# Column attention: three of four chunks of the denominator added on GpSimd, with the product, the key parts and the lower queries moved

**Trace summary.** How to read it: one execution, slowest core, us unless ns; L and a number is a source line. 1 busy time by engine, 2 the same in 40 slices (tenths; PEclk the granted TensorE clock), 3 DMA queues, 4 the chain that set the end, 5 groups by cost and what they waited for, 6 DMA issues and landing times. The chain is left out here.

```text
span 1900.1 us, 28517 instructions
## 1 busy us (share of the span) xinstructions
PE 1750.7 (92%) x9574; PEld 1291.3 (68%) x9574; DVE 1234.3 (65%) x2515; ACT 810.2 (43%) x1484; POOL 731.0 (38%) x512
## 2 busy tenths in 40 slices
PE   4999999999996999999999428999999999999996
PEld 2555555545445888888888326888888878888885
DVE  7677677677546877877877575675555555555553
ACT  3777776767673334334334202333232333333331
POOL 6456665656551111111212003243435343535342
PEclk9999999999998999999999658999999999999998
DMA  6666656565522212212212212243433343424341
GB/s 174 158 159 166 155 149 165 153 159 148 149 71 79 67 56 77 88 55 77 83 61 78 94 40 90 90 132 108 132 116 122 101 125 97 127 95 128 96 110 23
DMA packets 137808, 206.77 MB, mean 109 GB/s; under 512 B 40408, under 2 KB 40408, under 8 KB 137696
## 3 DMA queue, kind: packets, MB, share of 16 engines
q1 hardware_dynamic: 108944, 161.82, 28.3%
q0 software_dynamic: 7808, 18.36, 4.7%
q10 hardware_dynamic: 20944, 25.14, 4.6%
HBM read 120.61 MB, written 33.80 MB: 81 GB/s over the span
## 5 line engine op out<-in xcount | busy, mean ns | idle before, releaser
L571 DVE TENSOR_REDUCE maxima<-ps_s 128x1 fp32r<-128x512 f32 x512 | 321.4, 682 | 149.4 <-PE ps_s L667 148.6
L1691 POOL TENSOR_TENSOR w_lo<-w_raw,w_hi 128x512 fp32r<-128x512 f32 x128 | 222.5, 1738 | 421.6 <-ACT w_hi L1684 413.8
L447 ACT ACTIVATE probs<-ps_st 128x512 f32<-128x512 f32 x512 | 269.9, 602 | 77.0 <-PE ps_st L675 74.1
L1849 ACT ACTIVATE hidden<-ps_h 128x512 f32<-128x512 f32 x128 | 76.7, 599 | 457.3 <-PE ps_h L1971 457.3
L667 PE MATMUL ps_s<-k_stack,q_stack 96*128 96x512 f32 x512 | 246.9, 488 | 24.7 <-DMA q_stack<-q_nat 13.1
L1899 DVE CAST hidden_hi<-hidden 128x512 fp32r<-128x512 f32 x128 | 56.8, 444 | 299.4 <-ACT hidden L1849 150.6
L667 PEld LDWEIGHTS ps_s<-k_stack,q_stack 96*128 96x128 f32 x512 | 158.2, 309 | 122.8 <-DVE maxima L571 65.7
L1698 DVE TENSOR_TENSOR w_lo<-w_raw,w_hi 128x512 fp32r<-128x512 f32 x128 | 217.0, 1696 | 0.0
L675 PE MATMUL ps_st<-q_stack,k_stack 97*128 97x512 f32 x512 | 206.5, 406 | 7.6 <-ACT probs L447 6.9
L1971 PE MATMUL ps_h<-rows_t_hi,w_hi 128*128 128x512 f32 x512 | 205.6, 401 | 2.0 <-DVE rows_t_lo L1877 1.4
L1971 PE MATMUL ps_h<-rows_t_lo,w_hi 128*128 128x512 f32 x512 | 203.0, 397 | 0.0
(11 more groups left out here) (255 smaller groups left out, 3392.1 us busy)
## 6 DMA issues: line engine op xcount, KB each, us to landing
w_raw<-in_L_ffn_W SPq DMA_DIRECT2D x64, 1024.0 KB, 7.5
k_stack<-k_nat SPq DMA_DIRECT2D x128, 128.0 KB, 2.8
q_stack<-q_nat SPq DMA_DIRECT2D x120, 128.0 KB, 2.6
ctx_nat<-in_ctx SPq DMA_DIRECT2D x32, 256.0 KB, 3.1
k_stack<-k_nat SPq DMA_DIRECT2D x128, 64.0 KB, 3.2
memt_d<-v_nat SPq DMA_DIRECT2D x32, 256.0 KB, 2.4
raw_up<-memt_d SPq DMA_DIRECT2D x16, 512.0 KB, 3.5
mem_raw<-in_ctx SPq DMA_DIRECT2D x16, 512.0 KB, 5.3
```

The costliest lines, as they stand in the source:

```text
L447: nc.scalar.activation(probs[:, (NT * t + k) % CHUNKS, h, :], ps_st[n % RING][:], ACT.Exp, scale=SCALE).then_inc(ring_read, 1)
L571: nc.vector.tensor_reduce(maxima[:, h, j:j + 1], ps_s[n % RING][:], AX, ALU.max).then_inc(reduced, 1)
L1691: self.nc.gpsimd.tensor_tensor(self.w1[1][:, r], self.raw(t)[0], self.w1[0][:, r], ALU.subtract).then_inc(self.w1_lo_done, 1)
L1849: nc.scalar.activation(hidden[:, t % 2, :], ps_h[:, t % 2, :], ACT.Gelu).then_inc(gelu_done, 1)
```

**Old kernel.**

- time, median of 3 runs: 1905.21 us (1901.96 to 1905.56)
- the profiled execution: time: 1901.87 us
- its span: 1900.1 us
- busy in the span: PE, DVE, ACT, POOL: 92%, 65%, 43%, 38%
- the first v copy to the last one of the attention: 12.7 to 553.5 us
- busy from 104 to 146 us of 42.0: PE, DVE, ACT, POOL: 40.80, 29.79, 29.34, 24.51 us
- granted TensorE clock, span: 0.964

**Computes.**

```python
def _L0_xattn_ref(q, k, v):
    qh = q.reshape(b * h, d // h, m)
    kh = k.reshape(b * h, d // h, -1)
    vh = v.reshape(b * h, c // h, -1)
    scale = 1.0 / jnp.sqrt(jnp.asarray(d // h, dtype=q.dtype))
    qk = jnp.einsum('bdm,bdn->bmn', qh, kh) * scale
    sm = jax.nn.softmax(qk, axis=-1)
    ret = jnp.einsum('bmn,bcn->bcm', sm, vh)
    return ret.reshape(b, c, m)
...
x = x + jnp.tanh(g_xattn[0]) * _L0_xattn_ref(_layernorm(x, axis=-1), ctx_2048, ctx_2048)
```

**Change tried.** GpSimd adds chunk 2 to the sums as well, in a second pass of four additions per tile, and TensorE's own product of chunk 2 with ones goes. `denominator_of_sums` of the tile before stands after step 5 and no longer after step 9. The lower part of the keys is taken on DVE, after step 6, in place of GpSimd. On GpSimd the lower part of the queries stands ahead of the residual of two tiles back.

```diff
-    DENS = 3
+    DENS = 2
...
         def _(pool):
-            def k_lo(t):
-                if t >= TILES:
-                    return
-                pool.wait_ge(k_hi_ready, t + 1)
-                nc.gpsimd.tensor_tensor(k_nat[:, t % 2, 1, :], ctx_nat[:, t % 3, :], k_nat[:, t % 2, 0, :],
-                                        ALU.subtract).then_inc(k_lo_ready, 1)
...
+            def add_third(t):
+                for h in every:
+                    pool.wait_ge(ring_read, item(t, 2, h) + 1)
+                    pool.wait_ge(summed, 2 * HEADS * t + h + 1)
+                    nc.gpsimd.tensor_tensor(sums[:, h, :], sums[:, h, :],
+                                            probs[:, (NT * t + 2) % CHUNKS, h, :], ALU.add).then_inc(summed, 1)
...
             for t in range(TILES):
-                k_lo(t + 3)
                 add_chunks(t)
+                add_third(t)
+                q_lo(t + 3)
                 residual(t - 2)
-                q_lo(t + 3)
...
-                    if old % NT < 2:
-                        act.wait_ge(summed, HEADS * (old // NT) + h + 1)
+                    if old % NT < 3:
+                        act.wait_ge(summed, 2 * HEADS * (old // NT) + (HEADS if old % NT == 2 else 0) + h + 1)
                     elif h == 0:
-                        act.wait_ge(den_done, DENS * (old // NT) + old % NT - 1)
+                        act.wait_ge(den_done, DENS * (old // NT) + 1)
...
+            def k_lo(t):
+                if t >= TILES:
+                    return
+                dve.wait_ge(k_hi_ready, t + 1)
+                nc.vector.tensor_tensor(k_nat[:, t % 2, 1, :], ctx_nat[:, t % 3, :], k_nat[:, t % 2, 0, :],
+                                        ALU.subtract).then_inc(k_lo_ready, 1)
...
                 for i in range(NT * HEADS):
                     maximum(NT * HEADS * (t + 1) + AHEAD + i)
+                    if i == FIRST + 2:
+                        k_lo(t + 3)
...
-                if k == 2:
-                    wait(pe, den_out, t)
+                wait(pe, den_out, t)
                 for h in range(HEADS):
                     mm = nc.tensor.matmul(ps_od[1][rows_of(h), :], c["ones"][:, 0:ROWS],
-                                          probs[:, (NT * t + k) % CHUNKS, h, :], start=(k == 2), stop=False)
+                                          probs[:, (NT * t + k) % CHUNKS, h, :], start=True, stop=False)
...
-                pe.wait_ge(summed, HEADS * t + HEADS)
+                pe.wait_ge(summed, 2 * HEADS * (t + 1))
...
                     if i == FIRST:
                         numerator(t - 1, 3)
                         denominator(t - 1, 3)
+                    if i == FIRST + 1:
+                        denominator_of_sums(t - 1)
                     if i == SECOND:
-                        denominator_of_sums(t - 1)
                         numerator(t, 0)
                         numerator(t, 1)
                         v_transpose(t + 1)
                 numerator(t, 2)
-                denominator(t, 2)
```

More of the change, by code:

```diff
@@ L382, in _ @@
             pool.wait_ge(preset, 1)
-            k_lo(0)
             q_lo(0)
             stack_q(nc.gpsimd, 0)
-            k_lo(1)
             q_lo(1)
             stack_q(nc.gpsimd, 1)
-            k_lo(2)
             q_lo(2)
             for t in range(TILES):
-                k_lo(t + 3)
                 add_chunks(t)
+                add_third(t)
+                q_lo(t + 3)
                 residual(t - 2)
-                q_lo(t + 3)
             residual(TILES - 2)
@@ L613, in strip_reciprocal @@
                 nc.vector.reciprocal(recip_strip[:], strip[:]).then_inc(strip_done, 1)
+            k_lo(0)
             for part in range(2):
+                if part == 1:
+                    k_lo(1)
                 for t in range(0 if part == 0 else 1, 1 if part == 0 else QUAD):
@@ L621, in _ @@
                 negated_mean(part)
+            k_lo(2)
             for n in range(HEADS * NT + AHEAD):
```

**Forecast.** In the attention it took ordinary tiles as bound by PE (TensorE), long ones by DVE (VectorE). 1905 - 21 (product) + 14 (long tiles) + 1 (start) = 1899 us; it said 1898, range 1883 to 1913.

**Outcome.** The kernel now needs 1.0% more time.

The changed kernel took 1920.08 us (median of 4 runs, 1917.96 to 1929.66), the kernel before 1903.59 us beside it: a ratio of 1.0101, with a 95% interval of 1.0081 to 1.0121. It is slower by 1%. The profiled execution took 1920.26 us, its span is 1918.5 us. Nearly all of it lies in the attention: its last v copy starts at 568.75 us, where before it was 553.48; what follows it grew by 3.1 us only. Of these 15.3 us 3.4 stand at the start: the third v copy comes at 66.62 us and no longer at 63.21.

The account below looks back on a forecast made before the run.

Parts of the forecast that it names:

- The saving on TensorE: Attention, ordinary tiles: one group of products with ones fewer per tile, nearly all its time showing, 25 x 0.85 = 21 us saved.
- Moving the product of the sums changes only its place.: Attention, TensorE: the move itself has no cost, and lets GpSimd begin its additions about four steps sooner.
- I expect that to fit: GpSimd, each tile: 11 operations of 1.29 us, 14.2 us in a tile of 15.0, about 1 us to spare.
- Small steps waiting on GpSimd: Seven long tiles, DVE: keys about 1 us, three to four more small steps waiting about 0.6 us each; 14 us in all.
- Keys on VectorE: DVE: lower keys take 0.71 us, more beside GpSimd; room in ordinary tiles, about 1 us paid in each long one.
- The start: Start of the attention: DVE now waits for the keys there, which may cost 1 us.
- The strongest way to end slower: Every tile: ring of maxima stalls PE; ordinary gain only 0.3 us, long lose 3; 1918 us; slower by over 0.2%: 0.26.

**Why the prediction was wrong.**

The prediction was 1898 us (1883 to 1913), faster; it is 1920 us, slower by 1%. The main cause: GpSimd's second pass of four additions in each tile. Without it (chunk 2 then missing from the denominators) the changed kernel took 1898.5 us and not 1920.1, 21.6 us less (0.9975 of the time of the kernel before, not 1.0101). For the most part it takes that much because VectorE's small normalization steps wait until GpSimd's additions end, TensorE then waits for VectorE, and its clock falls to 1.2 GHz. And the saving that was to pay for it did not come: removing TensorE's product alone from the kernel before gave 1904.9 against 1904.3 us.

Taken one after another, by the medians: the product away, 0.6 us more; the product of the sums moved, with the order of GpSimd's queue, 13.8 less; the lower keys to VectorE, 7.4 more; the second pass, 21.6 more. That makes 15.8 of the 16.5 us measured. Below, a tile is the time between two v copies; every second one is short (15.8 us before), every fourth holds the small normalization steps, and half clock is TensorE at 1.2 GHz.

**The saving on TensorE: "in some 25 ordinary tiles nearly all of it should show", 21 us.** This step failed. That a product costs 0.9 us was right: with the product removed alone, a short tile went from 15.83 to 15.00 us. But short tiles are not three in four, they are every second one; of the eight others without normalization steps six took 17.3 us and more before the change, which the prediction had not looked at. With the product alone removed the 15 short ones gave back 11 us (15.88 to 15.12) and the 14 others took 12 (means of 18.0 to 18.9). There TensorE has waits, and the product had filled a part of the time: without it, TensorE spent 47.8 us of the attention at half clock and not 10.2, and it waited 11.8 us for rows of maxima that were still on their way, not 0.5. A product of 0.84 us in 32 tiles is 27 us of work, yet from the first v copy to the last TensorE's busy time fell by 6.0 us and the rest of its time grew by 8.9. The Trainium skill, TensorE: Matmul & The Clock Gate, Part 1, says that the gate sets the clock by how busy TensorE has been recently; the trace agrees: a microsecond busy for 0.70 and one for 0.49 stood ahead of the fall from 1.00 to 0.54 and 0.50.

**"Moving the product of the sums changes only its place."** It changed more. With the second pass left out and the keys on GpSimd, the kernel took 1891.1 us, about 13 us less than with the product removed alone (0.9941 and 1.0003 of the kernel before); the two differ by this move and by the order of two operations in GpSimd's queue. The tiles with steps went from 19.29 to 17.20 us, half clock from 47.8 to 6.8 us, and GpSimd's additions are over when the first small steps come (0.16 us each), while the short tiles paid 0.7 us. How these 13 us divide between the move and the queue was not tried.

**"I expect that to fit" (GpSimd's eleven operations).** Nearly right: GpSimd still waits 79.6 us in all for the product of the sums, in 29 of the tiles; only its residual comes later, and ScalarE waits for that 11 times from 60 to 550 us, 9.5 us in all. Its time was not the trouble; that it holds VectorE up was.

**Small steps waiting on GpSimd, "2 us more each, 14 us in all".** The mechanism was right, but the cost was put too low. The small steps grew from 37.6 to 50.7 us, 1.9 us for each of seven tiles, and the second pass took 2.2 us in each tile with steps (19.32 us with it, 17.11 without it), 13 us in the six tiles from the third v copy on. What was left out is the rest of its cost: nearly 7 us in the eight others, which hold no small step, and 1 us in the short ones, some 21 in all. What it does in those eight is not shown beyond this: they ran 13.7 us at half clock with it and 3.4 without. The Trainium skill, SBUF — State Buffer, "Who interferes with whom", says that a VectorE instruction with two SBUF inputs contends with a GpSimd instruction that reads SBUF, and one with at most one input, outside the two-port modes, does not. The trace agrees in part: maxima (one input, from PSUM) kept their 0.68 us, the reciprocals of the strips (one input) 0.25 us, and the steps with two inputs waited. But the first three steps read one tile alone and waited too (1.00, 0.73 and 0.72 us on average, 0.16 with the second pass left out). The same section counts `tensor_scalar`, which they are, among the instructions that can enter a two-port mode; no run here shows which mode they ran in.

**Keys on VectorE, 0.71 us and more under contention.** They took 0.79 us. Moved alone in the kernel before they cost nothing that can be measured (1907.1 against 1904.3 us, ratio 0.9987 to 1.0023). With the product gone they seem to cost about 7 us (1898.5 against 1891.1 us), which the intervals don't separate from nothing with certainty. Taken two steps sooner, they made it 1931.2 us: a small step then stood for 4.33 us behind four additions.

**The start, 1 us.** In the profiled execution the third v copy came 3.4 us later than before. The keys alone are not shown to be the reason: with only the product removed, and the keys on GpSimd, it came 2.1 us later.

**The strongest way to end slower: VectorE and GpSimd block each other in every tile, 1918 us.** It gave the time but not the reason in full. They do block each other, but in the tiles with steps for the most part: these lost 0.8 us each and not 3, while the short ones lost 0.4 us in place of a gain of 0.3. That its sum came near the measured time is luck.

How many of the 21.6 us are lower clock and how many plain waiting can be read from the profiled executions with and without the second pass, in which TensorE has the same 2579 instructions between the first and the last v copy: of 20.7 us there, 7.2 are time in which it is not busy, and 13.5 are longer busy time, with 47.8 us at half clock against 13.7. It does not follow that a held clock alone would give 13.5 us back. Useless products put into the waits cut the half clock to 13.7 us in the profiled execution, and its attention was 5.4 us shorter, but the median of its runs was 1922.9 us, no better than the changed kernel. With the thirteen steps cut to two, the changed kernel took 1899.5 us and the one before 1896.6: 14 of the 16.5 us are gone with the steps.

**What to carry to other kernels.**

Work given to GpSimd has to be priced on VectorE too: look for small VectorE instructions whose length varies (0.14 and 0.85 us for the same one), those that read one tile alone included, and count how many more will begin while GpSimd is busy. A TensorE product taken away pays only where TensorE is the limit at that point; measure the length of each kind of tile, not the mean share of busy time, and try the removal alone first. Where TensorE already waits, less work for it can lower its clock, and waits and clock together can cost as much as the work did: here 27 us of products went and no time was gained.

**What the runs showed of the hardware.**

- A VectorE step on 128x4 elements (0.16 us with GpSimd idle), which reads one tile alone, stood for 4.33 us through four GpSimd additions in a row, and ended 0.02 us after the last of them. The Trainium skill, SBUF — State Buffer, "Who interferes with whom", says that the instruction issued first holds the shared pair of ports for its whole length and that the other blocks. In the changed kernel the step waited for one addition (1.14 us), but with the keys taken two steps sooner for all four in six of seven tiles, and with the thirteen steps cut to two in one of seven (4.82 us). There the measurement decides, and why it differs is open.
- TensorE's clock fell without a long pause: in a stretch of 3.6 us with 2.42 us busy, whose longest wait was 0.89 us, and in one with the shares 0.70 and 0.49 of two microseconds.
- 256 matmul instructions fewer left TensorE's busy time about as it was, while more of it ran at half clock (1750.7 and 1756.2 us over the span). At half clock the same instruction is busy for longer: a score product of 0.40 us shows 0.63 us there.
- A group of products with ones that stands alone between the score products cost 0.4 us more than directly behind the other groups (15.4 against 15.0 us for the last two short tiles).
